# Cross attention: the negated maxima of the last four key blocks are laid into the score banks ahead of the scores

## The diff under test

For key blocks 4 to 7 `shift` is gone. Instead TensorE multiplies `pick` by `m_row` once in each unit into the X banks, behind the scores of blocks 2 and 3 (`spread_shift`), VectorE copies the two banks to `m_all` in SBUF (`copy_shift`), and ScalarE writes `m_all` into the score banks of each of the four blocks (`preload`); the scores are then added to what stands there. As the X banks are taken for a while, maximum steps 3 to 6 of the next unit each move one place later in TensorE's order, and step 7 to behind `q_job`. VectorE's order keeps its sequence, with the copy put in behind step 2.

```diff
+PRE = 4
+        m_all = sx("m_all", [P, 2, T], F32)
 # ScalarE
+            def preload(unit, kb):
+                act.wait_ge(mb_ok, unit + 1)
+                act.wait_ge(ex_ok, kb_count(unit, kb - 2))
+                r = S_BANK + 2 * (kb % 2)
+                act.activation(banks[:, r:r + 2].rearrange("p h t -> p (h t)"), m_all[:].rearrange("p h t -> p (h t)"),
+                               ACT.Copy).then_inc(pre_ok, 1)
...
                     for kb in (2, 3):
                         exp_x(unit, kb)
+                    for kb in (4, 5):
+                        preload(unit, kb)
                     if earlier:
                         copy_sum(unit - 1, nb)
...
                     for kb in (4, 5):
                         exp_x(unit, kb)
+                    for kb in (6, 7):
+                        preload(unit, kb)
 # VectorE
+            def copy_shift(unit):
+                dve.wait_ge(mb_ps, unit * 2 + 2)
+                if not (isinstance(unit, int) and unit == 0):
+                    dve.wait_ge(pre_ok, pre_count(unit - 1, KB - 1))
+                dve.tensor_copy(m_all[:].rearrange("p h t -> p (h t)"),
+                                banks[:, X_BANK:X_BANK + 2].rearrange("p h t -> p (h t)")).then_inc(mb_ok, 1)
...
                     max_x(unit + 1, 0)
                     max_x(unit + 1, 1)
                     low_k(unit + 1, nb, 1)
-                    for s in range(2, 6):
+                    max_x(unit + 1, 2)
+                    copy_shift(unit)
+                    for s in range(3, 6):
                         max_x(unit + 1, s)
                     inverses((0, 1))
                     max_x(unit + 1, 6)
 # TensorE
-                if not (isinstance(unit, int) and unit == 0 and kb < 2):
+                if kb >= PRE:
+                    pe.wait_ge(pre_ok, pre_count(unit, kb))
+                elif not (isinstance(unit, int) and unit == 0 and kb < 2):
                     pe.wait_ge(ex_ok, kb_count(unit, kb - 2))
...
-                                  start=(n == 0), stop=False)
+                                       start=(n == 0 and kb < PRE), stop=(n == 2 and kb >= PRE), skip_group_check=(kb >= PRE))
+                        if n == 2 and kb >= PRE:
+                            mm.then_inc(st_ps, 1)
...
+            def spread_shift(unit, more):
+                pe.wait_ge(mx_ok, max_count(unit + 1, 2) if more else max_count(unit, 7))
+                for h, rows in enumerate(ROWS):
+                    pe.matmul(banks[:, X_BANK + h], pick[rows, :], m_row[rows, :], start=True, stop=True).then_inc(mb_ps, 1)
...
                     for kb in (2, 3):
                         score(unit, b, kb)
                         shift(unit, kb)
-                    if more:
-                        next_max(unit + 1, nb, 3)
+                    spread_shift(unit, more)
...
                     if more:
-                        next_max(unit + 1, nb, 4)
+                        pe.wait_ge(mb_ok, unit + 1)
+                        max_step(unit + 1, nb, 3)
                     for kb in (4, 5):
                         score(unit, b, kb)
-                        shift(unit, kb)
                     if more:
-                        next_max(unit + 1, nb, 5)
+                        next_max(unit + 1, nb, 4)
...
                     if more:
-                        next_max(unit + 1, nb, 6)
+                        next_max(unit + 1, nb, 5)
                     for kb in (6, 7):
                         score(unit, b, kb)
-                        shift(unit, kb)
                     if more:
-                        next_max(unit + 1, nb, 7)
+                        next_max(unit + 1, nb, 6)
                     if not last:
                         pe.wait_ge(k_out, k_count(unit + 2, 0))
                         q_job(unit + 2, p + 1, b)
+                    if more:
+                        next_max(unit + 1, nb, 7)
                     weigh_x(unit, p, b, 4)
                     weigh_x(unit, p, b, 5)
```

More of the change, by code:

```diff
@@ L259, in mk_decoder @@
         st_ps = sem("st_ps")
+        mb_ps = sem("mb_ps")
+        mb_ok = sem("mb_ok")
+        pre_ok = sem("pre_ok")
         ex_ok = sem("ex_ok")
@@ L371, in kb_count, with pre_count @@
             return unit * KB + kb + 1
+        def pre_count(unit, kb):
+            return unit * (KB - PRE) + kb - PRE + 1
         def add_count(unit, kb):
@@ L1748, in score @@
                     for h, rows in enumerate(ROWS):
-                        pe.matmul(banks[:, S_BANK + 2 * (kb % 2) + h], k[b][rows, keys], q[b][rows, :],
-                                  start=(n == 0), stop=False)
+                        mm = pe.matmul(banks[:, S_BANK + 2 * (kb % 2) + h], k[b][rows, keys], q[b][rows, :],
+                                       start=(n == 0 and kb < PRE), stop=(n == 2 and kb >= PRE), skip_group_check=(kb >= PRE))
+                        if n == 2 and kb >= PRE:
+                            mm.then_inc(st_ps, 1)
             def shift(unit, kb):
```

## What the kernel has to compute

```python
# x: (2, 512, 256) after layer norm; ctx: (2, 1024, 128); 16 heads of 64
qh = (q @ Wq).reshape(B, N, 16, 64).transpose(0, 2, 1, 3)
kh = (kv @ Wk).reshape(B, M, 16, 64).transpose(0, 2, 1, 3)
vh = (kv @ Wv).reshape(B, M, 16, 64).transpose(0, 2, 1, 3)
scores = jnp.einsum('bhnd,bhmd->bhnm', qh, kh) * 64 ** -0.5
attn = jax.nn.softmax(scores, axis=-1)          # maxima subtracted inside
out = jnp.einsum('bhnm,bhmd->bhnd', attn, vh)
```

## The kernel as it stood

| | us |
|---|---|
| median of three runs | 842.39 (841.97 to 844.6) |
| profiled execution | 839.35 |
| its span | 837.6 |
| PE busy | 802.0 (96%) |
| DVE busy | 550.4 (66%) |
| ACT busy | 383.5 (46%) |
| POOL busy | 478.6 (57%) |

### One profiled run, no edit

How to read it: one execution, slowest core, us unless ns; L and a number is a source line. 1 busy time by engine, 2 the same in 40 slices (tenths; PEclk the granted TensorE clock), 3 DMA queues, 4 the chain that set the end, 5 groups by cost and what they waited for, 6 DMA issues and landing times.

```text
span 837.6 us, 14547 instructions
## 1 busy us (share of the span) xinstructions
PE 802.0 (96%) x4912; PEld 534.7 (64%) x4912; DVE 550.4 (66%) x911; ACT 383.5 (46%) x612; POOL 478.6 (57%) x377
## 2 busy tenths in 40 slices
PE   3989989799999999999999999999999999999997
PEld 3746655455555555555555547868888888888885
DVE  5548887656777677666666758875555555555554
ACT  3867764554455455554555465433222223222222
POOL 4245420588888888888888885123444434343430
PEclk9989999999999999999999999999999999999999
DMA  6550001400001010101000001103323242323231
GB/s 196 173 155 2 3 1 36 114 26 22 23 24 41 25 41 25 41 25 41 25 25 25 26 1 41 39 1 138 131 88 131 88 131 88 131 92 127 96 104 51
DMA packets 34722, 54.28 MB, mean 65 GB/s; under 512 B 3776, under 2 KB 22976, under 8 KB 34560
## 3 DMA queue, kind: packets, MB, share of 16 engines
q1 hardware_dynamic: 34688, 53.83, 20.2%
HBM read 44.25 MB, written 9.57 MB: 64 GB/s over the span
## 4 chain that ended last, share of the span: by engine, by line
PE 85%; DVE 9%; ACT 3%; issue 1%; POOL 1%; DMA 1%; DVEq 0%; ACTq 0%; SPq 0%; POOLq 0%
PE banks L1768 14%; PE banks L2076 11%; PE banks L2000 11%; PE banks L1749 10%; PE banks L2077 10%; PE banks L2078 10%; PE banks L1649 5%; PE banks L1757 3%; PE banks L1591 2%; PE banks L1777 2%; DVE nmx L1212 1%; PE banks L1734 1%; PE banks L1564 1%; PE banks L1579 1%; DVE on_l L1337 1%
## 5 line engine op out<-in xcount | busy, mean ns | idle before, releaser
L603 POOL TENSOR_TENSOR acc<-acc,pT 128x1024 f32<-128x1024 f32 x94 | 224.4, 2387 | 22.2 <-POOL acc L603 10.3
L1212 DVE TENSOR_REDUCE nmx<-banks 128x1 f32<-128x512 f32 x250 | 161.0, 686 | 96.2 <-PE banks L1649 96.2
L872 ACT ACTIVATE pT<-banks 128x1024 f32<-128x1024 f32 x128 | 124.4, 1023 | 68.9 <-PE banks L1757 68.9
L656 POOL CAST wf_h<-wf_raw 128x512 fp32r<-128x512 f32 x64 | 47.3, 738 | 167.9 <-PE banks L2000 106.2
L1768 PE MATMUL banks<-pT,v_f 128*64 128x512 f32 x512 | 126.3, 605 | 0.0
L2078 PE MATMUL banks<-nT_h,wf_l 128*128 128x512 f32 x272 | 107.2, 394 | 0.0
L2077 PE MATMUL banks<-nT_l,wf_h 128*128 128x512 f32 x272 | 107.0, 393 | 0.0
L2076 PE MATMUL banks<-nT_h,wf_h 128*128 128x512 f32 x272 | 106.3, 391 | 0.0
L1434 DVE TENSOR_TENSOR hid_l<-hid,hid_h 128x512 fp32r<-128x512 f32 x68 | 66.0, 970 | 45.7 <-ACT hid_h L991 45.7
L991 ACT ACTIVATE hid_h<-hid 128x512 fp32r<-128x512 f32 x68 | 43.0, 633 | 107.2 <-DVE hid L1430 100.7
L1415 DVE TENSOR_TENSOR gc<-c_bc,sg 128x512 f32<-128x512 f32 x62 | 43.1, 695 | 60.1 <-ACT sg L987 60.1
(11 more groups left out here) (238 smaller groups left out, 1502.3 us busy)
## 6 DMA issues: line engine op xcount, KB each, us to landing
c_bc<-comb_dram SPq DMA_DIRECT2D x31, 512.0 KB, 4.0
wf_raw<-wf_dram SPq DMA_DIRECT2D x34, 384.0 KB, 4.3
v_f<-v_dram SPq DMA_DIRECT2D x16, 512.0 KB, 3.3
v_dram<-v_st SPq DMA_DIRECT2D x24, 256.0 KB, 3.7
wraw<-wx_dram SPq DMA_DIRECT2D x8, 320.0 KB, 3.7
v_dram<-o_all SPq DMA_DIRECT2D x8, 256.0 KB, 2.5
x_sb<-x_dram SPq DMA_DIRECT2D x2, 512.0 KB, 4.1
ctxT<-ctxT_dram SPq DMA_DIRECT2D x1, 1024.0 KB, 8.9
```

The costliest lines, as they stand in the source:

```text
L603: pool.tensor_tensor(dst, left, this, ALU.add).then_inc(add_ok, 1)
L872: act.activation(pT[:, kb].rearrange("p h t -> p (h t)"), banks[:, r:r + 2].rearrange("p h t -> p (h t)"), ACT.Exp).then_inc(ex_ok, 1)
L1212: dve.tensor_reduce(nmx[:, s % QB, h, s // QB:s // QB + 1], banks[:, bank + h], AX.X, ALU.max, negate=True)\
```

## Forecast, written ahead of the run

TensorE was taken to bound cross attention; thirteen units growing 3.9 us each (51 us), the first by 2, the last two winning 0.7 each, gave 842.4 + 52 = 894 us, range 878 to 904.

## Measured

The edit cost 8.5% of the run time.

| | before | changed |
|---|---|---|
| median, us | 842.18 (838.33 to 844.6, 4 runs) | 912.33 (910.47 to 914.49, 4 runs) |
| ratio | | 1.0852 (95% interval 1.0822 to 1.0882) |

What follows compares the result with a forecast made beforehand.

Steps and rivals of the forecast that it cites:

- What bounds it: Cross attention: TensorE was taken as the bound, hardly stopping in a unit of about 22.3 us.
- The main cause, VectorE's order: Before the q job: reciprocals and step 6's reduction now delay the low part of k; q job starts 2.65 us later.
- The step that failed: At the q job: 2.65 us later start, TensorE having nothing to do; no slower clock counted behind it.
- The last two units: Units without a q job: each was to win 0.7 us.
- The first unit: First unit, without reciprocals: was to grow by 2 us.
- Saved shifts: On TensorE: four shifts of 0.22 us removed, one product added, saving about 0.7 us a unit, 11 us in sixteen.
- Carry into the next unit: VectorE's last two reciprocals and low part of q, 2.5 us, run over; step 1 holds TensorE up some 0.95 us.
- Step 7 behind the q job: On TensorE: adds a change of tile shape, about 0.3 us with the step.
- ScalarE and VectorE's own new work: ScalarE's four preloads and VectorE's copy, each about 1 us, fit into time in which those engines wait.

## Afterwards

### Why the prediction missed its range

The forecast was slower, 894 us within 878 to 904. It came out slower, at 912.33. The main cause of the slowdown is VectorE's order: TensorE's maximum steps were moved later, VectorE's work was not, and the products for the queries of a later unit (the q job) waited for it. With the changed kernel's VectorE order moved as well, preloads kept, the kernel took 855.1 us in place of 912.3. What the forecast left out is the half clock at which TensorE ran behind that wait. Point by point:

- **What bounds it.** Said: TensorE hardly stops in the kernel before, so every wait put before it counts. Held: a steady unit of 22.33 us became one of 27.31 us, and ten such units make 49.8 of the 69.9 us by which the stage grew from its first turned maxima to its last.
- **The main cause, VectorE's order.** Said: since the maximum steps move later on TensorE and VectorE's sequence stays, the first two reciprocals and the reduction of step 6 now stand between the reduction of step 5 and the low part of k, which must be read out before the q job may write its bank, and the q job starts 2.65 us later. Held: without the 0.55 us that the unit had lost at its beginning, the q job starts 2.63 us later (3.18 in all). That the two agree so closely is luck: the reduction of step 5 came 0.3 us later than forecast, since less was saved ahead of it (the spread product, 0.24 us, had not been taken off there), and from there to the q job it took 4.74 us (418.92 to 423.66), not 5.05. With the steps moved alone, no preload and no copy, the kernel took 909.5 us. The Trainium skill, TensorE: Matmul & The Clock Gate, section "Architectural detail: the array is 16× 32×32, not 1× 128×128", calls VectorE's queue a strict FIFO. The trace agrees: the low part of k, whose input ScalarE had written by 419.05, started at 422.93, when the operations ahead of it were through.
- **The step that failed: the q job and what follows were priced at full clock.** The sum took the stall as idle time alone. In the trace the products behind the idle 2.80 us ran at a granted clock of 0.50, 1.2 GHz, and the q job took 2.86 us in place of 1.59, 1.27 us more in a steady unit. With 11 products put into the wait, which nothing reads, the q job waited as before, ran at a granted clock of 1.00, took 1.59 us, and the kernel took 896.0 us. That is 16 of the 18 us by which the forecast fell short; in the two profiled executions the stage from its first turned maxima to its last took 389.32 us with these products and 405.58 without, and a steady unit 25.94 and 27.31. The Trainium skill, TensorE: Matmul & The Clock Gate, section "What's actually happening", says that the array's clock is gated down to 1.2 GHz when TensorE has been idle and comes back to 2.4 GHz with activity. The steady units agree: 0.50 behind the idle wait, 1.00 with the wait filled.
- **The last two units.** Said: without a q job they win 0.7 us each. Wrong: they lost 3.75 and 1.56 us. In the fifteenth unit step 7 took the q job's place and waited until VectorE had reduced step 6 (2.30 us), and the clock fell there too (0.67 between 558.70 and 562.10). In the last, a block's scores waited 1.47 us for the preload. The first unit grew by 4.0 us (29.34 against 25.34), where 2 was said.
- **Saved shifts.** Said: 0.7 us a unit, net of the spread product. Wrong, though nearly hidden in the sum: two kernels that differ only in whether preloads stand in for the four shifts took 855.1 us with them and 853.7 without, no difference beyond the spread of their runs. Once VectorE's reduction of a maximum step is what the next step waits for, taking more work out between the two brings nothing; they stand 1.91 us apart.
- **Carry into the next unit.** Said: two late reciprocals and the low part of q hold up step 1 by 0.95 us. The direction held, the size was about half: 0.44 us at step 1, 0.55 with the restart behind it. VectorE's first reduction of the unit was 0.80 us late (it began at 403.55, step 0 at 402.19, and before there were 0.56 us between the two), not 1.3.
- **Step 7 behind the q job.** Said: 0.3 us. Measured: 0.53 (426.52 to 427.05) in the changed kernel.
- **ScalarE and VectorE's own new work.** Said: it fits into their waits. Held but for the last unit: against 63.2 us of preloads, the weight loads of TensorE's scores waited for them three times between 175 and 600 us, 2.9 us together.

The account of one steady unit, forecast and measured, us: step 1 held up 0.95 and 0.55; the q job's later start, saved shifts taken off, 2.65 and 2.63; the q job at half clock 0 and 1.27; step 7 behind it 0.3 and 0.53; together 3.9 and 4.98. Without the half clock a steady unit grew by 3.61 us (25.94 against 22.33), not 3.9, and so thirteen of them were forecast 3.8 us too high, against 8.7 us too low for the first unit and the last two in the changed kernel, part of which is half clock again. That the kernel with the wait filled came to 896.0 us, so near the forecast's 894, is therefore luck in part.

### What to carry to other kernels

When work moves later in one engine's order, go through the order of every engine that serves it: an operation that had been ahead of a critical one may now be behind an input that comes late. Price an idle stretch of TensorE with what runs behind it, by the granted clock, and not by its own length alone. And before counting products saved, look whether another engine paces the stretch: between two maximum steps 0.46 us taken out gave 0.27. Look too at the units at the ends of a loop by themselves: here the unit without a q job lost 3.75 us, because another step took over the wait.

### What the runs showed of the hardware that was not expected

A wait of 2.8 us, once in 27.3 us and with TensorE busy for nearly all the rest, was followed by a clock of 0.50 over the next 2.9 us, in ten units one after another. Eleven products in that wait kept it at 1.00, so that the kernel with 11 products more in a unit had the shorter unit, 25.94 us (its turned maxima at 389.44 and 415.38).

The low clock did not lie at the same place in every unit of the changed kernel, and one unit had none. Near 235 us the q job still ran at full clock and the products behind it at half, and that unit took 26.93 us (212.77 to 239.70). In the next unit the q job waited 2.90 us as elsewhere, ran at full clock, and the unit took 25.38 us (239.70 to 265.08), at a granted clock of 1.00 throughout:

```profile
261.20 0.50 PE L2116 MATMUL banks<-nT_h,wx_h 128*128 128x512 f32 x1 [2.90 <-DVE k_l L1221]
...
260.00:263.00 3.00, 1.80 (x8) 1.23 (x8) 1.14 (x2) 0.11 (x1) 2.64 (x3) 1.00 0.00 0
```

What sets the place of the low clock, and why this wait brought none, was not tried. The steady unit was 27.3 us long also in the kernel with nothing but the steps moved; whether that is more than chance is open as well.
